# First attention's scores as fp32 matmuls of 32 rows instead of bf16 pieces gathered by DMA

## The diff under test

Queries and keys are laid out with a head in each quadrant of 32 partitions (8 rows of data, one for the maximum, the rest zero), four heads a group, by weight matrices that ScalarE spreads into zeroed tiles. Scores are fp32 matmuls of 32 rows, straight from these. The negated maxima stand in a mostly zero tile `mt`; small matmuls against the identity turn them, and VectorE adds the result to the group's queries, whose ninth row meets a row of ones in the keys. All DMAs of pieces and maxima go, and the memsets of `qst` and `kst`. Constants and the first attention's weights are loaded by ScalarE's queue. Item 0's projections stand between the first nine tiles; its norms come in the second group; units of transposed scores begin in the second group instead of the third.

```diff
-        qst = slab[0:96, 1]...bitcast(bf16)...
-        kst = sb("kst", [96, H, S], bf16)
+        qg, kg = sb("qg", [128, 4, NQ]), sb("kg", [128, 4, S])
+        mt = sb("mt", [128, 2, QF + 1, 128])
...
-        LATE = 5
+        LATE = 1
+        THREE = 24
...
 # SP
-            def keys(a):
-                for c in range(2):
-                    sp.dma_start(kst[24 * c + 8 * a:24 * c + 8 * a + 8, :, :], kpieces[:, a, :]).then_inc(a_st, 16)
...
-            for g in range(H // HG):
-                sp.wait_ge(a_mr, g + 1)
-                heads = qst[72:75, HG * g:HG * g + HG, :]
-                sp.dma_start(heads[:, :, 0:128 * QF], mrows[:, g % 2, 0:128 * QF]).then_inc(a_mrow[g % 2], 16)
...
 # PE
-            mm(bank(2)[0:LAT], wl0_sb[:], xT[:]).then_inc(a_lat, 1)
-            mm(bank(1)[:, 0:NQ], wq0_sb[:], xT[:, S - NQ:S]).then_inc(a_q, 1)
+            mm(bank(1), wl4, xT[:]).then_inc(a_lat, 1)
+            mm(bank(0)[:, 0:NQ], wqp[:, 0, :], xT[:, S - NQ:S]).then_inc(a_q, 1)
             pe.wait_ge(a_latA, 1)
-            mm(bank(3), wk0_sb[:], latA[0:LAT, :]).then_inc(a_k, 1)
+            for g in range(4):
+                r = slice(32 * g, 32 * g + 32)
+                mm(bank(4 + g), wkp[r, :], latA[r, :]).then_inc(a_k, 1)
+            pe.wait_ge(b_ok, 1)
+            for g in range(1, 4):
+                mm(bank(g)[:, 0:NQ], wqp[:, g, :], xT[:, S - NQ:S]).then_inc(a_q, 1)
...
             def l0_tile(n):
...
-                    h, q = HG * g + j % HG, j // HG
-                    i = mm(o, qst[:, h, 128 * q:128 * q + 128], kst[:, h, :])
+                    c, q = j % HG, j // HG
+                    r = slice(32 * c, 32 * c + 32)
+                    i = mm(o, qg[r, g, 128 * q:128 * q + 128], kg[r, g, :])
...
             def l0_maxima(n):
...
-                for q in range(QF + 1):
-                    i = pe.transpose(o.bitcast(bf16)[0:3 * HG, 128 * q:128 * q + 128],
-                                     mpc[:, g % 2, q].rearrange("p c h -> p (c h)"), identb[:])
-                i.then_inc(a_mt, 1)
+                for q in range(QF):
+                    mm(o[:, 128 * q:128 * q + 128], mt[:, g % 2, q, :], ident)
+                mm(o[:, 128 * QF:NQ], mt[:, g % 2, QF, :], fold[:]).then_inc(a_mt, 1)
...
             def l0_unit(n):
-                lot, c = n // 4, n % 4
-                h = HG * (lot // 2) + c
+                g, k, c = n // 8, n // 2 % 4, 2 * (n % 2)
...
-                for k in range(2):
-                    t = 2 * (lot % 2) + k
-                    i = mm(unit_banks(n)[:, k, 0:NQ], kst[:, h, 128 * t:128 * t + 128], qst[:, h, :])
+                for h in range(2):
+                    r = slice(32 * (c + h), 32 * (c + h) + 32)
+                    i = mm(unit_banks(n)[:, h, 0:NQ], kg[r, g, 128 * k:128 * k + 128], qg[r, g, :])
...
+            def item0(j):
+                if j == 2:
+                    pe.wait_ge(a_qe, 2)
+                    query(0, 0)
...
+                l0_tile(n)
+                if g == 0:
+                    item0(j)
+                elif 9 * g + j >= 11 and 9 * (g - 1) + j - 2 < 9 * 3:
+                    t = 9 * (g - 1) + j - 2
+                    if t % 9 < 8:
+                        l0_weigh(8 * (t // 9) + t % 9)
...
 # ACT
+            act.dma_start(const_sb[:], const).then_inc(ld_k, 16)
+            act.dma_start(wq0_sb[:], wq0).then_inc(ld_g, 16)
...
+            copy(wqp[:].rearrange("p g (j e) -> p g j e", j=4)[:, :, :, 0:DH],
+                 wq0_sb[:].rearrange("p (d g j) -> p g j d", d=DH, g=4)).then_inc(pad_a, 1)
...
+            for g in range(4):
+                act.wait_ge(a_k, g + 1)
+                act.activation(kg[:, g, :], bank(4 + g), ACT.Identity, bias=bqk[:, g, 1:2]).then_inc(a_ke, 1)
...
 # DVE
-            pieces_of(qf, qpieces, lo, a_pq)
...
-            pieces_of(kf, kpieces, lo_k, a_pk)
+            for g in range(4):
+                v.wait_ge(a_q, g + 1)
+                v.tensor_scalar(qg[:, g, :], bank(g)[:, 0:NQ], bqk[:, g, 0:1], float(DH) ** -0.5, ALU.add, ALU.mult).then_inc(a_qe, 1)
...
+            def lower_queries(g):
+
                 v.wait_ge(a_mt, g + 1)
...
+                v.tensor_tensor(qg[:, g, :], bank(4 + turns.index((g, MT)) % 3)[:, 0:NQ], qg[:, g, :], ALU.add).then_inc(a_mr, 1)
...
 # POOL
+            pool.memset(sel[:], 0.0).then_inc(zero_w, 1)
+            pool.memset(wqp[:], 0.0).then_inc(zero_w, 1)
+            pool.memset(wkp, 0.0).then_inc(zero_w, 1)
...
+            pool.memset(mt[:], 0.0).then_inc(zero_m, 1)
...
-            pool.memset(kst[64:96, :, :], 1.0).then_inc(init_p, 1)
-            pool.memset(qst[64:96, :, :], 0.0).then_inc(init_p, 1)
```

More of the change, by code:

```diff
@@ L105, in gated_stack_kernel @@
         mean128 = const_sb[:, 580:612]
-        identb = sb("identb", [128, 128], bf16)
         ident4 = sb("ident4", [128, 128], bf16)
@@ L118, in gated_stack_kernel @@
         wq0_sb, wl0_sb = sb("wq0_sb", [128, 128]), sb("wl0_sb", [128, LAT])
-        wk0_sb, wv0_sb = sb("wk0_sb", [LAT, 128]), sb("wv0_sb", [LAT + 1, 128])
+        wk0_sb, wv0_sb = sb("wk0_sb", [128, 128]), sb("wv0_sb", [LAT, 128])
+        bl_sb, bv_sb = sb("bl_sb", [128, 4]), sb("bv_sb", [128, 128])
         wog_sb = sb("wog_sb", [128, 4, 128])
@@ L152, in over @@
             return temps[:, first:first + n].rearrange("p n t -> p (n t)")
-        PT = [over(3 * n, 3)[:, 0:4 * 2 * NQ].rearrange("p (c k t) -> p c k t", c=4, k=2) for n in range(2)]
-        qst = slab[0:96, 1].rearrange("p k a c -> p (k a c)")[:, 0:H * NQ // 2].bitcast(bf16).rearrange("p (h t) -> p h t", h=H)
-        kst = sb("kst", [96, H, S], bf16)
+        pt_own = sb("pt_own", [128, 4 * 2 * NQ])
+        PT = [a.rearrange("p (c k t) -> p c k t", c=4, k=2) for a in
+              (slab[:, 1].rearrange("p k a c -> p (k a c)")[:, 0:4 * 2 * NQ], pt_own[:])]
+        qg, kg = sb("qg", [128, 4, NQ]), sb("kg", [128, 4, S])
         V32 = over(6, 2).rearrange("p (k h c) -> p k h c", k=KT, h=H)
-        pieces = oT[:].rearrange("p g h t -> p (g h t)").bitcast(bf16)
-        qpieces = pieces[:, 0:3 * NQ].rearrange("p (c t) -> p c t", c=3)
-        kpieces = pieces[:, 3 * NQ:3 * NQ + 3 * S].rearrange("p (c t) -> p c t", c=3)
+        spare = temps[:, 8]
+        wqp = spare[:, 0:512].rearrange("p (g m) -> p g m", g=4)
+        sel = spare[:, 512:1024].rearrange("p (g m) -> p g m", g=4)
+        wkp, wl4, hot = temps[:, 9, 0:128], temps[:, 9, 128:256], temps[:, 9, 256:384]
+        bqk, blk, fold = sb("bqk", [128, 4, 2]), sb("blk", [128, 4]), sb("fold", [128, 32])
+        mt = sb("mt", [128, 2, QF + 1, 128])
         l0 = V[1][:].rearrange("p w c -> p (w c)")
-        qf, kf = l0[:, 0:NQ], l0[:, 512:512 + S]
         onorm = l0[:, 0:4 * NQ].rearrange("p (g t) -> p g t", g=4)
@@ L165, in gated_stack_kernel @@
         rden = kr[1][:].rearrange("p k t -> p (k t)")[:, 2 * S:2 * S + NQ]
[L166 to L169, removed]
+        latA = kr[1][:].rearrange("p k t -> p (k t)")[:, 0:S]
+        mx0 = sb("mx0", [128, HG, MT])
         rawT, rq0 = sb("rawT", [128, OWN, 32]), sb("rq0", [128, OWN])
@@ L175, in gated_stack_kernel @@
         gate, fin = temps[:, 0, 0:NQ], temps[:, 1, 0:NQ]
-        scr_q = nc.dram_tensor("scr_q", [5, 128, NQ], bf16, kind="Internal").ap()
         PS = ctx.enter_context(nc.psum_tensor("PS", [128, 4096], f32))
@@ L193, in gated_stack_kernel @@
         ld_qkv, ld_wo, ld_w = sems("ld_qkv"), sems("ld_wo"), sems("ld_w")
-        init_p, init_a = sem("init_p"), sem("init_a")
+        init_p, init_a, zero_w, zero_m, ones_v, pad_a, b_mm, b_ok = (
+            sem(n) for n in ("init_p", "init_a", "zero_w", "zero_m", "ones_v", "pad_a", "b_mm", "b_ok"))
         i_var, dv, i_xn, i_tr, i_xT = (sem(n) for n in ("i_var", "dv", "i_xn", "i_tr", "i_xT"))
[L196 to L200, removed]
+        a_q, a_lat, a_latA, a_k, a_vmm, a_v, a_qe, a_ke = (
+            sem(n) for n in ("a_q", "a_lat", "a_latA", "a_k", "a_vmm", "a_v", "a_qe", "a_ke"))
+        a_f = sem("a_f")
+        a_s, a_mx, a_mp, a_mt, a_mr = (sem(n) for n in ("a_s", "a_mx", "a_mp", "a_mt", "a_mr"))
         a_sT, a_exp, a_pv, a_raw, a_rT, a_den, a_rec, a_on, a_acc, a_out = (
@@ L229, in gated_stack_kernel @@
         turns.append((H // HG - 1, MT))
+        THREE = 24
         def unit_banks(n):
-            return bank(2 * (n % 2 if n < 16 else (n - 16) % 3), 2).rearrange("p (k t) -> p k t", k=2)
+            return bank(2 * (n % 2 if n < THREE else (n - THREE) % 3), 2).rearrange("p (k t) -> p k t", k=2)
         def need(eng, s, n):
@@ L297, in _ @@
             projections(0)
+            sp.dma_start(par_all[:], par).then_inc(ld_c, 16)
             sp.dma_start(rot_sb[:], rot.rearrange("p (a t) -> p a t", a=4)).then_inc(ld_rot, 16)
-            def keys(a):
-                for c in range(2):
-                    sp.dma_start(kst[24 * c + 8 * a:24 * c + 8 * a + 8, :, :], kpieces[:, a, :]).then_inc(a_st, 16)
[L306 to L320, removed]
```

(206 more changed lines are left out.)

9 lines of the change are left out of this document (2 added, 7 removed).

## What the kernel has to compute

```python
x = L0_attn_x                                  # (4, 512, 128)
xn = layernorm(x)
# first attention: 16 heads of 8, keys and values from a latent of 32
q = xn @ Wq + bq;  latent = xn @ Wl + bl
k, v = latent @ Wk + bk, latent @ Wv + bv
attn = softmax(q @ k.T * 8 ** -0.5)            # full 512 x 512, per head
s = (attn @ v) @ Wo + bo
# gate: six layers of windowed attention (16 heads of 64, window 32) and feed-forward
g = silu(six_layers(xn))
return x + s * g
```

## Baseline

| | |
|---|---|
| time, median of 3 runs | 618.39 us (617.41 to 619.39) |
| profiled execution, span of the slowest core | 614.7 us (cores 604.3 to 614.7) |
| busy: TensorE matmul / weight load | 448.4 us (73%) / 344.6 us (56%) |
| busy: VectorE / ScalarE / GpSimd | 431.6 (70%) / 235.1 (38%) / 277.1 us (45%) |
| last chain, shares of the span | issue 32%, VectorE 24%, TensorE 19%, GpSimd 17%, DMA 5% |
| first query of the stack's item 1 starts | 102.79 us |

### One profiled run, no edit

How to read it: one execution, slowest core, us unless ns; L and a number is a source line. 1 busy time by engine, 2 the same in 40 slices (tenths; PEclk the granted TensorE clock), 3 DMA queues, 4 the chain that set the end, 5 groups by cost and what they waited for, 6 DMA issues and landing times.

```text
span 614.7 us, 20725 instructions; the slowest of 8 cores (604.3 to 614.7 us)
## 1 busy us (share of the span) xinstructions
PE 448.4 (73%) x8865; PEld 344.6 (56%) x8865; DVE 431.6 (70%) x1180; ACT 235.1 (38%) x509; POOL 277.1 (45%) x186
## 2 busy tenths in 40 slices
PE   0804789776887688787787687777877778786784
PEld 0501224565666577666675575666655667575673
DVE  7524962968757958858868866688676796758743
ACT  1310257443262363263355243532534335354232
POOL 9341101666336447346456246373362733546410
PEclk9966589898898897898898887978989879889777
DMA  7353002300300110300110201103011000000000
GB/s 191 87 68 119 0 2 74 101 4 2 106 2 3 37 36 3 104 2 3 37 37 17 90 3 37 36 2 106 2 36 36 3 2 4 2 3 2 2 3 10
DMA packets 19989, 21.71 MB, mean 35 GB/s; under 512 B 1444, under 2 KB 18515, under 8 KB 19827
## 3 DMA queue, kind: packets, MB, share of 16 engines
q1 hardware_dynamic: 19659, 20.01, 11.7%
q0 software_dynamic: 240, 0.39, 0.5%
HBM read 18.67 MB, written 0.52 MB: 31 GB/s over the span
## 4 chain that ended last, share of the span: by engine, by line
issue 32%; DVE 24%; PE 19%; POOL 17%; DMA 5%; ACT 1%; SPq 1%; POOLq 0%; DVEq 0%; ACTq 0%
PE PS L343 19%; POOL temps L1153 8%; DMA kst<-oT 4%; POOL oT L1181 4%; POOL qr L1162 2%; DVE root_t L811 2%; DVE mx L1103 2%; DVE temps L876 2%; POOL kr L1162 2%; POOL weights L1172 2%; DVE temps L915 1%; DVE rstd L804 1%; DVE qr L867 1%; DVE kr L867 1%; DVE psums L922 1%
## 5 line engine op out<-in xcount | busy, mean ns | idle before, releaser
L1153 POOL TENSOR_TENSOR temps<-temps,rot_sb 128x768 f32<-128x768 f32 (+5 forms) x48 | 96.0, 2011 | 84.6 <-ACT temps L693 84.5
L715 ACT ACTIVATE temps<-temps,low 128x64 f32<-128x64 f32 x256 | 66.4, 339 | 74.2 <-DVE low L908 74.2
L343 PE MATMUL PS<-xa,slab 128*128 128x192 f32 (+5 forms) x384 | 73.1, 341 | 17.5 <-DVE xa L1013 6.2
L343 PE MATMUL PS<-V,temps 32*32 32x64 f32 x4064 | 79.8, 234 | 7.7 <-DVE temps L915 5.0
L343 PEld LDWEIGHTS PS<-V,temps 32*32 32x32 f32 x4064 | 69.6, 117 | 21.7 <-issue 15.2
L343 PEld LDWEIGHTS PS<-xa,slab 128*128 128x128 f32 x384 | 62.4, 198 | 25.7 <-issue 15.3
L693 ACT ACTIVATE temps<-PS,par_all 128x768 f32<-128x768 f32 (+5 forms) x48 | 41.9, 874 | 88.4 <-PE PS L343 47.9
L1162 POOL TENSOR_TENSOR kr<-kr,temps 128x768 f32<-128x768 f32 (+5 forms) x24 | 41.9, 1745 | 63.1 <-DVE kr L867 43.5
L1181 POOL TENSOR_TENSOR oT<-oT,rd_row 128x384 f32<-128x384 f32 (+4 forms) x48 | 47.6, 996 | 48.9 <-DVE oT L939 48.9
L1172 POOL TENSOR_TENSOR weights<-rk_row,rn 128x768 f32<-128x768 f32 (+4 forms) x24 | 31.9, 1331 | 79.9 <-DVE rk_row L894 79.9
L736 ACT ACTIVATE hid<-PS,hbias 128x192 f32<-128x192 f32 (+9 forms) x36 | 14.4, 401 | 114.3 <-PE PS L343 114.2
(11 more groups left out here) (127 smaller groups left out, 784.7 us busy)
## 6 DMA issues: line engine op xcount, KB each, us to landing
slab<-qkv SPq DMA_DIRECT2D x6, 1536.0 KB, 8.5
wo_sb<-wo SPq DMA_DIRECT2D x6, 512.0 KB, 4.1
w_sb<-w SPq DMA_DIRECT2D x6, 341.0 KB
rot_sb<-rot SPq DMA_DIRECT2D x1, 896.0 KB, 12.1
kst<-oT SPq DMA_DIRECT2D x6, 128.0 KB
w_sb<-w SPq DMA_DIRECT2D x6, 128.0 KB
slab<-scr_q SPq DMA_DIRECT2D x1, 648.0 KB
kst<-oT POOLq DMA_DIRECT2D x3, 128.0 KB, 7.2
```

The lines of the kernel that those rows point to most:

```text
L343: return pe.matmul(o, l, r, start=start, stop=stop, **k)
L715: n = act.activation(seg, seg, ACT.Exp, bias=low[:, par, p, w:w + 1], scale=-1.0)
L1153: pool.tensor_tensor((uq, uk)[t][:, :, 0:n], (qE, kE)[t][:, :, 0:n], rot_sb[:, 2 * t + 1:2 * t + 2, W * ka:W * e].broadcast_to([128, GP, n ...
```

## Measured

| | before | after |
|---|---|---|
| time, median | 617.9 us (617.1 to 619.4) | 640.63 us (640.02 to 647.39) |
| profiled execution, spans of the cores | 604.3 to 614.7 us | 605.4 to 638.8 us |
| first score tile starts (core profiled) | 53.39 us | 32.31 us |
| first query of item 1 starts | 102.79 us | 134.56 us |
| memsets of `qst`, `kst`, DMAs of pieces | on the path | gone |

A forecast was written before the change was run, and what follows sets the result against it. The prediction took the first 103 us to be bound by a wait for copies of bf16 pieces; 35 us gained at the start, less 9 for the first item's work and 8 for fp32, made 18 us, so 600 us, range 587 to 613.

The forecast's parts named there:

- the work given back: First attention: 9 us of the first item's projections, values and norms between tiles, plus 8 us extra for fp32 scores.
- the forecast gain: First 103 us: 35 us from the earlier start, minus 9 and 8 us given back, 18 us earlier in sum.
- The wait for the copies of bf16 pieces (23.4 us) and the memsets go: Before the first score tile: the 23.44 us wait for copies into 96-row operands goes, as do memsets delaying the norm.
- The first score tile starts near 18 us, 35 us earlier: Start of the first attention: first tile near 18 us instead of 53.39, with queries and keys ready from two evictions.
- The two gains named, 23.4 and 5 us: Before the first tile: 23.44 us of piece copies gone; norm without memsets, possibly 8 us earlier, counted as 5.
- 32-row matmuls of different quadrants overlap: Score tiles: eight instructions of four 32-column matmuls took 0.69 us, alone over 2, so overlap was expected.
- 9 us of projections and 8 us of fp32 are given back: First attention: first item's projections, values and norms stand between tiles, 9 us; fp32 scores add about 8 us.
- The price of the fp32 scores, 8 us: 36 tiles and 64 transposed ones: 67 us if all ran alone; overlap leaves about 8 us of extra time.
- the worst case: Score phase: no overlap, or only at the lower clock; whole 67 us, ending near 108 us, 624 us; slower given 0.08.

## Afterwards

### Why the prediction was wrong

Forecast were 600 us, 18 us less; measured were 640.6, 22.7 us more. Two steps failed. The start was mis-sized by 14 us, which with 4 us on the work given back used up the forecast gain. And fp32 was priced at TensorE's upper clock, while most cores ran it at the lower one, which made the loss. The steps in order:

- **The wait for the copies of bf16 pieces (23.4 us) and the memsets go.** Right. The copies are gone from the chain, and the norm's two small VectorE steps fell from 4.45 and 3.79 to 0.17 us each; they had ended with GpSimd's memsets.
- **The first score tile starts near 18 us, 35 us earlier.** Wrong by 14: 32.3 us. The two gains named, 23.4 and 5 us, make 28 and not 35; the making of the pieces and the issue of their copies, 21.26 to 29.90 us in the chain before, went uncounted. The small constants moved to ScalarE's queue, while the sync engine's queue no longer waited before its bulk loads, some 4 MB. The last constant landed at 21.7 us. With nothing changed but a wait ahead of the bulk loads the first tile started at 18.3 to 19.5 us and the kernel took 633.2 us. The mechanism held; a new collision was overlooked.
- **32-row matmuls of different quadrants overlap.** Right. The four key projections of 32 rows and 512 columns, all four quadrants, on the slowest core, and below them one score tile by itself:

```profile
29.38 1.34 PE L315 MATMUL PS<-kr,temps 32*128 32x512 f32 x8
...
34.88 1.12 PE L315 MATMUL PS<-kg,qg 32*128 32x512 f32 x2
```

  Four in 1.34 us, where one alone took 1.12: 4 x 1.12 / 1.34 = 3.3 times. On the other seven cores the four took 1.48 to 2.09 us, 3.0 to 2.1 times. The Trainium skill ("TensorE: Matmul & The Clock Gate", Part 3: Packing small matmuls) has 3.07 times for four such tiles; the trace agrees on the fastest cores and falls short of it on the others.
- **9 us of projections and 8 us of fp32 are given back.** Nearly right at full clock: on the cores that kept it the first attention took 99.9 - 32.4 = 67.5 us from the first tile, against 99.1 - 52.6 = 46.5 us on core 0 before, so 21 us more where 17 were forecast. What each of the two cost by itself was not separated.
- **The price of the fp32 scores, 8 us.** This step failed and decided the outcome. The fp32 prices came from a stretch at the upper clock (0.47 us for 256 columns), and the low clock entered only the worst case, in which the matmuls do not overlap or do so only at that clock, priced at 624 us. Six of eight cores ran most of the phase at 1.2 GHz, and the program ends with its slowest core: 132.8 us against 99.9 us at the end of the weighing, 33 us, the largest single loss. Late start 14, work given back 4 and clock 33 make 51 us; the first attention was forecast to end at 103 - 18 = 85 us and on the slowest core ended near 134, 49 later.

The main cause of the slowdown, then: TensorE is the bound of the first attention after the change, as fp32 matmuls of 32 rows, and on most cores it works at half its clock there. That the change costs nothing in the net where the clock holds is shown within one execution: the cores that kept it reached the end of the phase at 99.9 us and ended at 605.4 and 610.9 us, where all cores before had 98.8 to 101.0 and 604.3 to 614.7. What the clock goes with was tried by adding 24 matmuls between the score tiles. With 128 rows and 512 columns each, the granted clock was 1.00 on all eight cores from 60 to 110 us (646.0 us); with the same 24 cut to 32 rows it was 0.50 to 0.64 on seven of eight, with TensorE busy 95% of the time or more (665.0 us). That pair leaves pauses as a rival, since the first kernel had none in that stretch and the second one or two of 1.1 us. With 128 rows and 192 columns (677.1 us) there was no pause either, and still the clock fell on three cores of eight, on one of them near 95 us after TensorE had been busy without a break from 54 us on; another was busy for 50.0 of 50 us at 0.59. So the low clock needs no idleness to come or to stay, and full matmuls of 512 columns hold the upper one. In the changed kernel itself the falls came shortly behind a pause of 1.1 us or more (on core 1 a pause ended at 68.2 us and the clock fell near 71 us), so there a pause may have set them off; it does not account for the clock that stays low afterwards. And that it is fp32 which makes the low clock dear is shown by holding queries and keys in bf16, at lower precision: the clock was low there too, 0.62 to 0.82, and the kernel took 607.9 us, 0.981 of before (0.966 to 0.996).

The Trainium skill ("TensorE: Matmul & The Clock Gate", Part 1) says that the clock is throttled by default and that activity releases it; the two levels seen here agree. The Trainium skill (same page, "Why this matters for your kernels") also advises to keep pauses between bursts of matmuls short. That was not enough here: the slowest core was busy for 47.7 of 50 us at 0.50, with no pause over 1.2 us in that stretch, and there the measurement decides.

The trace of before had shown it, in a view by stretches, where bf16 made it cheap:

```profile
70.00:80.00 10.00, 9.49 (x44) 3.41 (x45) 7.96 (x19) 4.93 (x8) 1.69 (x1) 0.50 0.00 1
```

TensorE 95% busy with score tiles and transposed scores and a granted clock of 0.50, in the very stretch into which the change put fp32 matmuls in place of bf16 ones. An fp32 price taken at 1.00 did not belong there. Those bf16 matmuls have 96 rows, so the low clock is not bound to 32 rows.

Left open: what about the matmuls, their rows, columns or kind, decides whether the clock holds, and on which core it does. The core itself does not decide it, since in another execution of the same kernel core 1 was the one that ended first, at 609.6 us with a mean clock of 0.912. Also open is how little added work would hold it: 192 columns instead of 512 held it past 110 us on five cores of eight in one execution, and that kernel took 677 us. A version that gains with fp32 scores was not found. Scores as 128-row matmuls over zero-padded queries were not tried.

### What to carry to other kernels

Before pricing matmuls from a row, read the granted clock of the stretch where they will run and not of the one where the row stands; a busy TensorE can sit at 1.2 GHz for as long as the stage lasts. A program that ends with its slowest core pays for the unluckiest clock among the eight, so compare the cores within one execution: they are an experiment that costs nothing. When loads are spread over queues, ask what used to hold the large ones back.

### What the runs showed of the hardware

- TensorE's granted clock fell and stayed at 1.2 GHz for some 80 us on the slowest core while it was 95% busy (47.7 of 50 us), with matmuls of 32 rows; it differed between cores that ran the same program, by 33 us at the end of the stage.
- 24 added fp32 matmuls of 128 rows and 512 columns held it at 2.4 GHz on all eight cores; of 32 rows, on one core, and there not all the time; of 128 rows and 192 columns, on five, and on one of the others it fell after 40 us without a pause. At the upper clock the 32-row ones cost at most (115.8 - 99.9) / 24 = 0.66 us each, the 128-row ones 1.2 us.
- Loads of 0.55 MB on one queue landed at 21.7 us beside some 4 MB on another, with the 16 DMA engines fully busy from 10 to 20 us; with the bulk loads held back until they had landed, ScalarE was through with its wait for them at 7.8 to 8.0 us.
